# Group sums of ternary weights moved from TensorE to VectorE, and rotary scores of two heads on row halves

### Which function is being tuned?

```python
def ternary_quant(w_fp32, g=64):
    w = w_fp32.astype(jnp.bfloat16)
    w_g = w.reshape(-1, g)
    scale = jnp.clip(jnp.mean(jnp.abs(w_g), axis=-1, keepdims=True), 1e-08, None)
    q = jnp.clip(jnp.round(w_g / scale), -1, 1)
    w_hat = (q * scale).reshape(w.shape)
    return w + jax.lax.stop_gradient(w_hat - w)

# second attention, 16 heads: 128 plain and 64 rotary features, one k_rot for all heads
k = jnp.concatenate([k_pass, k_rot], axis=-1)
scores = jnp.einsum('bhqd,bhkd->bhqk', q, k) * scaling
```

### What was edited?

A second copy of the MLP weights (`wg0`) is loaded, laid out so that a group of 64 lies along the free axis of one partition. ScalarE takes its absolute values, VectorE reduces each group and scales the 128 x 24 results, SyncE stores them to device memory and reads them back broadcast over 64 partitions each, as `qs`. The group-sum matmuls and their evictions go. In the first head the rounding follows the softmax. In the second attention, an even head computes the rotary scores of its pair, one on partitions 0 to 63 and one on 64 to 127, into two banks (`bs` and `bk`); odd heads put their keys into `bv`.

```diff
+            def group_load(b, s):
+                if not first(b, 2):
+                    sp.wait_ge(absg_ready, b - 1)
+                sp.dma_start(wg[s][:], wg0[b]).then_inc(wg_in[s], 16)
+            def group_scales(b, s):
+                sp.wait_ge(gscale_ready, b + 1)
+                sp.dma_start(scales0[b].rearrange("h (g c) -> (h g) c", c=GCOLS), gscale[s][:]).then_inc(gscale_out, 16)
+                sp.wait_ge(gscale_out, 16 * (b + 1))
+                for h in range(2):
+                    rows_ = slice(h * QG, (h + 1) * QG)
+                    sp.dma_start(qs[s][rows_, :],
+                                 scales0[b, h:h + 1, :].to_broadcast([QG, 1536])).then_inc(qs_in[s], 16)
...
+            def group_abs(b, s, u):
+                act.wait_ge(wg_in[s], 16 * (u + 1))
+                if not first(b, 2):
+                    act.wait_ge(gsum_ready, b - 1)
+                nc.scalar.activation(absg[s], wg[s][:], ACT.Abs).then_inc(absg_ready, 1)
...
-            def scales(j, c):
-                cc = slice(512 * c, 512 * c + 512)
-                dve.wait_ge(sum_done, 3 * j + c + 1)
-                b = acc[c] if first(j) else bk
-                nc.vector.tensor_scalar(qs[:, cc], b[:, :], 1.0 / QG, SCALE_FLOOR, ALU.mult,
-                                        ALU.max).then_inc(sum_used, 1)
+            def group_sums(b, s):
+                dve.wait_ge(absg_ready, b + 1)
+                nc.vector.tensor_reduce(gsum[:], absg[s].rearrange("p (c i) -> p c i", i=QG), AX.X,
+                                        ALU.add).then_inc(gsum_ready, 1)
...
+                nc.vector.tensor_scalar(gscale[s][:], gsum[:], 1.0 / QG, SCALE_FLOOR, ALU.mult,
+                                        ALU.max).then_inc(gscale_ready, 1)
...
             def head0(j, s, u):
-                key_back(0, j)
+                key_back(0, j, s)
+                if not at(j, HEADS - 1):
+                    group_sums(j + 1, 1 - s)
                 if first(j):
-                    nearest(j, s, 1)
-                    nearest(j, s, 2)
-                    softmax(0, j)
+                    softmax(0, j, s)
+                    for c in range(3):
+                        nearest(j, s, u, c)
                     return
                 weights_back(0, j - 1)
                 if at(j, HEADS - 1):
-                    for c in range(3):
-                        scales(j, c)
-                    softmax(0, j)
+                    softmax(0, j, s)
                     weights_back(0, j)
                     return
-                scales(j, 0)
-                nearest(j, s, 0)
-                scales(j, 1)
-                nearest(j, s, 1)
-                scales(j, 2)
-                softmax(0, j)
-                nearest(j, s, 2)
-            for c in range(3):
-                scales(0, c)
-            nearest(0, 0, 0)
+                nearest(j, s, u, 0)
+                nearest(j, s, u, 1)
+                softmax(0, j, s)
+                nearest(j, s, u, 2)
+            group_sums(0, 0)
...
+            def rotary_scores():
+                for t in range(TILES):
+                    for i, rows_ in enumerate((slice(0, ROPE), slice(ROPE, P))):
+                        mm(score_bank[1][i][0:TT, tok(t)], qrT[rows_, tok(t)], krT[rows_, i, tok(t)],
+                           start=(t == 0), stop=False)
...
-                        mm(bk[:, 0:NT], w[:, 512:640], latT[:], start=True, stop=True).then_inc(a["k_done"], 1)
+                        if not first(j):
+                            pe.wait_ge(a[("logit_ready", "v_used")[s]], j)
+                        mm(key_bank[1][s][:, 0:NT], w[:, 512:640], latT[:], start=True,
+                           stop=True).then_inc(a["k_done"], 1)
...
-                    if n == 0 and not first(j):
-                        group_sums(j, s, 0)
+                    if n == 1 and s == 1:
+                        pe.wait_ge(a["k_used"], j + 1)
...
+                    if n == 1 and s == 0:
+                        rotary_scores()
                     for t in range(TILES):
-                        last = mm(bs[0:TT, tok(t)], qT[:, tok(t)], kT[:, tok(t)], start=True, stop=(n == 0))
-                        if n == 1:
-                            last = mm(bs[0:TT, tok(t)], qrT[:, tok(t)], krT[:, s, tok(t)], start=False, stop=True)
+                        last = mm(score_bank[n][s][0:TT, tok(t)], qT[:, tok(t)], kT[:, tok(t)], start=(n == 0),
+                                  stop=(n == 0 or t == TILES - 1))
```

More of the change, by code:

```diff
@@ L44 @@
 QG = 64
+GCOLS = 1536 // QG
 NIB = 8
@@ L109, in at, with audio_tower @@
     return isinstance(j, int) and j == n
-def audio_tower(nc, x, w_tok, cols, rows, wqkv0, wo0, wf0, wkva, wq1, wr1, wo1,
+def audio_tower(nc, x, w_tok, cols, rows, wqkv0, wo0, wf0, wg0, scales0, wkva, wq1, wr1, wo1,
                 words, scales1, out):
@@ L123, in audio_tower @@
         bq, bk, bv, bs = bank
+        key_bank, score_bank = ((bk, bk), (bk, bv)), ((bs, bs), (bs, bk))
         floor = (nc.sbuf_base + 31) // 32 * 32
@@ L144, in audio_tower @@
         sgnw = [part(regB, 9216 + s * 1536, 1536, BF16, 1) for s in range(2)]
-        qs = part(regB, 12288, 1536, BF16, 1)
         qm = part(regB, 13824, 1536, BF16, 1)
@@ L188, in audio_tower @@
         dq = sb("dq", [P, 3, DQ], U16)
+        wg = [nc.alloc_sbuf_tensor_at(f"wg{s}", [P, 1536], F32, offset=floor + 2 * NB0 * 1536 + 4 * 1536 * s)
+              for s in range(2)]
+        qs = [krT[:].rearrange("p i c -> p (i c)")[:, 0:768].bitcast(BF16), part(regB, 12288, 1536, BF16, 1)]
+        absg = [dq[:].rearrange("p a b -> p (a b)")[:, s * 1536:(s + 1) * 1536].bitcast(BF16) for s in range(2)]
+        gsum = sb("gsum", [P, GCOLS], F32)
+        gscale = [sb(f"gscale{s}", [P, GCOLS], BF16) for s in range(2)]
         sc_h = sb("sc_h", [P, NB1 * NSC], F16)
@@ L201, in audio_tower @@
         ones = sb("ones", [P, 2], F32)
-        groups = sb("groups", [P, P], BF16)
         zeros = sb("zeros", [P, D], BF16)
@@ L231, in audio_tower @@
         abs_ready, sgn_ready = sem("abs_ready"), sem("sgn_ready")
-        sum_done, sum_used = sem("sum_done"), sem("sum_used")
+        wg_in, qs_in = [sem(f"wg_in{s}") for s in range(2)], [sem(f"qs_in{s}") for s in range(2)]
+        absg_ready, gsum_ready, gscale_ready = sem("absg_ready"), sem("gsum_ready"), sem("gscale_ready")
+        gscale_out = sem("gscale_out")
         diff_ready, tern_ready = sem("diff_ready"), sem("tern_ready")
@@ L291, in _ @@
             sp.dma_start(rows_b[0:TT], rows.unsqueeze(0).to_broadcast([TT, 3, D])).then_inc(rows_in, 16)
-            sp.dma_start(wkva_s[:], wkva).then_inc(wkva_in, 16)
-            sp.dma_start(sc_h[:], scales1).then_inc(scales_in, 16)
+            def group_load(b, s):
[10 more added lines that the diff above has]
+                                 scales0[b, h:h + 1, :].to_broadcast([QG, 1536])).then_inc(qs_in[s], 16)
             def loads0(j, s, u):
@@ L303, in loads0 @@
                 sp.dma_start(wf[s], wf0[j]).then_inc(wf_in[s], 16)
+                if first(j):
+                    group_load(0, 0)
+                if not at(j, HEADS - 1):
+                    group_load(j + 1, 1 - s)
+                if not first(j, 2):
+                    group_scales(j, s)
                 if not first(j):
@@ L307, in loads0 @@
                 sp.dma_start(woring[s][:], wo0[j]).then_inc(A[0][f"wo_in{s}"], 16)
+                if at(j, 1):
+                    sp.dma_start(wkva_s[:], wkva).then_inc(wkva_in, 16)
+                    sp.dma_start(sc_h[:], scales1).then_inc(scales_in, 16)
+                    group_scales(0, 0)
+                    group_scales(1, 1)
             over_blocks(sp, HEADS, loads0)
@@ L351, in _ @@
             nc.gpsimd.memset(ident[:], 0.0)
-            nc.gpsimd.memset(groups[:], 0.0)
-            nc.gpsimd.memset(krT[:], 0.0)
             nc.gpsimd.iota(shift[:, 0:1], pattern=[[0, 1]], base=0, channel_multiplier=1)
@@ L358, in _ @@
                                          pattern=[[-1, P]], channel_multiplier=1))
-            link(nc.gpsimd.memset(groups[0:QG, 0:QG], 1.0))
-            link(nc.gpsimd.memset(groups[QG:P, QG:P], 1.0))
             link(nc.gpsimd.affine_select(out=clip[:], in_=clip[:], compare_op=ALU.is_ge, fill=0.0, base=0,
@@ L488, in _ @@
             raw(0, 0, 0)
+            group_abs(0, 0, 0)
             def norm_tokens(t):
@@ L559, in phase @@
                         raw(j + 1, 1 - s, u if s == 0 else u + 1)
+                    if n == 0 and not at(j, HEADS - 2) and not at(j, HEADS - 1):
+                        group_abs(j + 2, s, u + 1)
                 return phase
@@ L619, in _ @@
             raw(1, 1, 0)
+            group_abs(1, 1, 0)
             over_blocks(act, HEADS, head(0))
@@ L771, in _, with softmax @@
             embedded(3)
-            def softmax(n, j):
+            def softmax(n, j, s):
                 a = A[n]
                 dve.wait_ge(a["s_done"], j + 1)
```

(62 more changed lines are left out.)

### What did one profiled run look like?

How to read it: one execution, slowest core, us unless ns; L and a number is a source line. 1 busy time by engine, 2 the same in 40 slices (tenths; PEclk the granted TensorE clock), 3 DMA queues, 4 the chain that set the end, 5 groups by cost and what they waited for, 6 DMA issues and landing times. The chain is left out here.

```text
span 675.0 us, 10152 instructions
## 1 busy us (share of the span) xinstructions
PE 653.8 (97%) x3308; PEld 467.1 (69%) x3308; DVE 492.4 (73%) x956; ACT 243.4 (36%) x416; POOL 220.1 (33%) x226
## 2 busy tenths in 40 slices
PE   7998999999999999989999999999999999989994
PEld 3466777766666677758888897666666666757883
DVE  3878777777777677666655557778768768879886
ACT  1343223322333322365444322222222322367783
POOL 2114444444444444415754420000000000015995
PEclk8999999999999999999999999999999999999998
DMA  8802332323243422000140002342434424100001
GB/s 242 284 0 94 110 110 110 109 109 109 113 147 128 154 111 109 17 1 0 51 107 0 1 1 73 88 141 89 126 100 125 109 80 142 33 0 1 1 1 55
DMA packets 18954, 57.04 MB, mean 85 GB/s; under 512 B 3968, under 2 KB 3968, under 8 KB 18928
## 3 DMA queue, kind: packets, MB, share of 16 engines
q1 hardware_dynamic: 18928, 56.71, 26.3%
HBM read 55.78 MB, written 0.92 MB: 84 GB/s over the span
## 5 line engine op out<-in xcount | busy, mean ns | idle before, releaser
L1234 PE MATMUL bank<-xT,wring 128*128 128x448 f32 (+1 forms) x456 | 152.8, 484 | 0.6 <-ACT xT L504 0.6
L1234 PEld LDWEIGHTS bank<-xT,wring 128*128 128x128 f32 x456 | 80.0, 190 | 67.5 <-issue 66.5
L376 POOL TENSOR_TENSOR rstd<-mv,half 112x1 f32<-112x1 f32 x32 | 17.6, 549 | 265.4 <-DVE mv L713 254.1
L393 POOL TENSOR_TENSOR regB<-regB 128x512 bf16<-128x512 bf16 x48 | 55.7, 1161 | 126.2 <-DVE regB L826 126.2
L1183 PE MATMUL acc<-zT,woring 128*128 128x448 f32 x240 | 95.6, 541 | 0.0
L1183 PEld LDWEIGHTS acc<-zT,woring 128*128 128x128 f32 x240 | 43.3, 190 | 33.4 <-issue 33.4
L394 POOL TENSOR_TENSOR regA<-regB 128x512 bf16 (+1 forms) x48 | 56.8, 1183 | 8.2 <-POOL regB L393 7.3
L1246 PE MATMUL bank<-wring,xT 128*112 128x128 f32 x512 | 59.0, 272 | 0.0
L1246 PEld LDWEIGHTS bank<-wring,xT 128*112 128x112 f32 x512 | 58.1, 177 | 0.6
L804 DVE TENSOR_TENSOR smT<-bank,clip 112x448 f32<-112x448 f32 x32 | 20.0, 625 | 46.1 <-PE bank L1161 46.1
L552 ACT ACTIVATE sm<-sm 112x28 f32<-112x28 f32 x32 | 7.2, 226 | 127.6 <-DVE sm L784 127.6
(11 more groups left out here) (177 smaller groups left out, 1270.7 us busy)
## 6 DMA issues: line engine op xcount, KB each, us to landing
wring<-wqkv SPq DMA_DIRECT2D x16, 768.0 KB, 4.4
regB<-wf SPq DMA_DIRECT2D x16, 768.0 KB, 5.9
regB<-words SPq DMA_DIRECT2D x128, 66.0 KB, 2.2
woring<-wo SPq DMA_DIRECT2D x32, 256.0 KB, 2.6
wring<-wq SPq DMA_DIRECT2D x16, 384.0 KB, 3.3
regA<-w_tok SPq DMA_DIRECT2D x4, 512.0 KB, 8.7
wrope<-wr SPq DMA_DIRECT2D x8, 256.0 KB, 4.0
regA<-x SPq DMA_DIRECT2D x4, 448.0 KB, 9.8
```

What stands on the lines that cost most here:

```text
L393: link(nc.gpsimd.tensor_tensor(qr[:, cc], absw[s][:, cc], qd[:, cc], ALU.add))
L1234: last = mm(dst[:, cols_], w[:, at + k * P:at + (k + 1) * P], xT[:, k, cols_], start=(k == 0), stop=(k == KD - 1))
```

### How long did it take before?

| | |
|---|---|
| median of three runs | 676.45 us (674.29 to 678.89) |
| profiled execution | 676.85 us, its span 675.0 us |
| PE busy | 653.8 us (97%) |
| DVE busy | 492.4 us (73%) |
| ACT / POOL busy | 243.4 us (36%) / 220.1 us (33%) |
| 60 to 340 us: PE / DVE / POOL busy | 276.24 / 205.91 / 126.88 us of 280 |
| 440 to 560 us: PE / DVE busy | 120.00 / 89.10 us of 120 |

### What was expected?

The prediction took TensorE to set the pace where the change acts, at full granted clock. Its sum: 676.45 - 10.6 (group sums) + 3.7 (first head) - 4 (rotary scores) = 665.5 us, range 658 to 672.

### Did it help?

Faster: a run takes 0.5% less time than it did.

The changed kernel takes 672.79 us (median of 20 runs, 671.47 to 674.85) against 676.2 us (20 runs, 673.93 to 678.89) before: a ratio of 0.995, 95% interval 0.9939 to 0.996. That is 3.4 us less, where 10.9 us had been forecast. The profiled execution has a span of 670.8 us, 4.2 us under that of before.

What follows compares the result with a forecast made beforehand.

Steps and rivals of the forecast that it cites:

- What replaces them runs on engines with room: First attention: VectorE, ScalarE and the DMA queues take over the group sums within a head's time of about 15.3 us.
- Three group sums cost 0.66 us a head, 10.6 us in all: First attention, TensorE: each dropped bf16 group-sum matmul costs 0.22 us; 48 of them give 10.6 us saved.
- The reduction takes 1.7 to 3 us: First attention, VectorE: one reduction of 1536 bf16 elements a head takes about 1.7 to 3 us.
- The first head pays 3.7 us: First head: rounding after the softmax delays the mask; a 5.5 us TensorE stall replaces 1.83 us, 3.7 us lost once.
- The rotary scores give 4 us of at most 6.3: Second attention: 64 rotary scores take 12.6 us; overlapping row halves would save 6.3 us, no overlap nothing; 4 us counted.
- The strongest way to the other side: First attention: reduction slow beside GpSimd, VectorE over 15.5 us a head, TensorE waits every head, 682 us; slower given 0.07.

### Why was the prediction wrong: order, not load?

The forecast was 665.5 us; the kernel took 672.79. The main cause is that VectorE masks the turned attention weights too late in the first attention, because of where the new work stands in the order of VectorE and ScalarE, and TensorE, which weighs the values with them, waits for that mask. With the mask moved ahead of the new reduction, and the first head's rounding cut to one operation a chunk (which leaves out part of VectorE's work, none of TensorE's), the kernel took 662.19 us: 10.6 us were held back by these waits and the low clock behind one of them (that the group sums were priced at 10.6 us too is chance).

Step by step:

- *"What replaces them runs on engines with room"* (the group sums leave TensorE for VectorE and ScalarE, at no cost). This step failed. Room there was: with only the order changed, in VectorE's program or in ScalarE's, a head fell from 15.1 us to 14.68 to 14.76 us. But the step added up busy time and never followed the order. ScalarE's absolute values for the sums were queued behind two passes of 1.47 us, which follow the exponential; VectorE's reduction waits for them, the mask stands behind the reduction, and the next exponential follows the mask by way of two rounding chunks and the softmax. That ring needs 15.0 to 15.2 us a turn, barely under the 15.31 us of a head before. Moving ScalarE's pass to the front alone gave 669.05 us, moving the mask to the front alone, which also shortens the first stall, 667.24 us. In the changed kernel the ring cost 3.5 us by the distances of 13 heads, with no place in the forecast's sum; with the first stall out of the way it cost 5.1 us (667.26 us with the first head's rounding cut short, 662.19 us with the mask moved as well).
- *Three group sums cost 0.66 us a head, 10.6 us in all.* Slightly too high: with the ring open a head went from 15.31 to 14.72 us, 0.59 us. Without a group sum between the weighing and the scores, the output projection starts 0.05 to 0.13 us after the copy of the weighed values that it reads has ended, where before the copy had ended 0.34 us ahead of it. From its first matmul to the second it is now 0.48 us and not 0.39, and in every second head it starts 0.88 us after the scores and not 0.80. That the late copy is the cause was not tested.
- *The reduction takes 1.7 to 3 us.* It took 1.75 us, 1.14 ns an element, so its length was no problem. (The row named for the estimate, 0.96 us for 448 elements, would give 3.3 us and not 3 at the upper end.) The Trainium skill, VectorE: DVE Perf Modes, section "The perf-mode tier table", lists the reduction at the base rate for bf16 and fp32 alike, with none of the faster modes. The trace agrees for bf16, in that a 512-element product took 0.42 us, 0.82 ns an element; for fp32 no run here shows it, as the 448-element reduction reads its operand in strides.
- *The first head pays 3.7 us* (its rounding now follows the softmax and delays the next mask). The mechanism was right: TensorE idled 5.02 us where 5.5 was forecast, for 1.83 us before. What the term left out is the clock: after that gap the granted clock was 0.79 over 8 us, which costs another 1.7 us. With the first head's rounding cut short the gap went, the clock stayed at 1.00 in the same stretch, and the kernel took 667.26 us, 5.5 us less. That is what the stall and its clock cost in the changed kernel, after the part of the saving that the later heads lost again to the ring.
- *The rotary scores give 4 us of at most 6.3.* Alone they gave 2.15 us. The overlap is real (1.57 to 0.97 us a pair), but half of the gain is lost around it: 0.10 and 0.08 us at the change from 128 to 64 rows and back, and 0.10 us in the projection of the odd head.
- The strongest way to the other side was named as a reduction that runs slowly beside GpSimd, so that VectorE needs more than 15.5 us a head, 682 us in all (16 heads of 15.5 us come to about 679 by the forecast's other terms). The place was right and the reason wrong: the reduction took 1.74 us beside GpSimd and 1.75 us without it, and not its length but its wait held VectorE. GpSimd did lengthen the ring, by about 2.5 us a turn, through three other operations of VectorE; what the ring would do without that was not tried.

The misses add up roughly: the ring 3.5 us, the clock 1.7, the rotary scores 1.6 by the trace, the group sums 1.1 (16 times 0.07), less 0.5 for the shorter stall, 7.4 us, where 7.3 were missed. That this fits so well is partly luck, as the stretches at the start and the end of the kernel, which the forecast left alone, differed by -2.3 and +1.4 us.

Open: the 1.4 us that the changed kernel's profile loses at the end. There the stretch from 585 to 605 us, with the last waits of the second attention, had a mean granted clock of 0.91; of the five experiments' kernels, all with the same work there, four show 1.00 in it and one 0.91. So it comes and goes with the same work; why was not tried. That the first head's rounding could be moved to idle time without leaving work out was not tried.

### What carries over to other kernels?

When work is moved to an engine "with room", write down the new order on each engine in it and follow the waits once round: a ring over two engines sets a pace of its own, even where each of them has idle time left. Put what the bottleneck waits for ahead of what is only needed a head later. And price a new stall at the bottleneck with what follows it: here 5.0 us of idle TensorE brought 1.7 us more through the clock.

### What did the runs show of the hardware?

- An idle stretch of TensorE of 2.87 us was followed by the same low mean clock (0.79 from 72 to 80 us) as one of 5.02 us in the changed kernel, so part of those 8 us ran at 1.2 GHz and not at 2.4. Behind another stretch of 5.02 us, in the kernel with only ScalarE's pass moved, the mean was 0.66. Without a gap there the clock stayed at 1.00.
- VectorE's products and differences of two bf16 operands took 0.42 us alone and 1.26 us when they began while GpSimd had an operation running (VectorE from 62.75 us, GpSimd from 62.26 for 1.47 us): VectorE ended 0.28 us after GpSimd. So the first head's first chunk took 1.5 us and each other chunk over 3. The Trainium skill, SBUF — State Buffer, section "Who interferes with whom" and the summary behind it, has the two engines share one pair of ports, so that, when VectorE reads two operands from SBUF and GpSimd reads SBUF too, the second to begin waits for the first; the trace agrees.
- Two fp32 matmuls on the two row halves overlap: eight of 112 columns took 0.97 us, where in sequence on 128 rows they took 1.57, 1.62 times as fast and not twice. The Trainium skill, TensorE: Matmul & The Clock Gate, "Part 3: Packing small matmuls", has matmuls on different row groups run at the same time; the trace agrees, with less than the full factor, and with 0.10 us more ahead of the group and 0.08 us more behind it.
